# Multiplying the second gate row into the down projections instead of into the gathered rows

## The edit

GpSimd multiplies the gate row into the 16 expert down projections and the 4 chunks of the shared one, in SBUF, in place: nine experts ahead of the scatters, seven experts and the shared chunks behind them. TensorE waits for all 16 before the expert loop, and for the 4 before the shared down projection. In the tail ScalarE and GpSimd compute nothing any more; VectorE adds, for each tile, the shared product, then the two weighted gathered rows to `x_sb` in place.

```diff
--- before.py
+++ after.py
@@ -50,7 +50,7 @@
 UNROLL = 6
 
 SHARED_BANKS = (4, 5, 3, 1, 2, 0, 7, 6)
-POOL_TILES = 4
+FIRST_EXPERTS = 9
 
 
 
@@ -235,7 +235,7 @@
         dn_mm, y_ready = sem("dn_mm"), sem("y_ready")
         y_out = [sem("y_out0"), sem("y_out1")]
         got_y = [sem(f"got_y{n}") for n in range(TT)]
-        y0_ready, moe_ready, pool_out_ready = sem("y0_ready"), sem("moe_ready"), sem("pool_out_ready")
+        wd_scaled, sd_scaled = sem("wd_scaled"), sem("sd_scaled")
         out_ready, out_done = sem("out_ready"), sem("out_done")
         dve_chain, max_chain = sem("dve_chain"), sem("max_chain")
 
@@ -431,10 +431,7 @@
             load_rows(j + 2, 0)
 
             for t in range(TT):
-                if t < TT - POOL_TILES:
-                    sp.wait_ge(out_ready, t + 1)
-                else:
-                    sp.wait_ge(pool_out_ready, t - (TT - POOL_TILES) + 1)
+                sp.wait_ge(out_ready, t + 1)
                 sp.dma_start(out_t[:, t, :], x_sb[:, t, :]).then_inc(out_done, 16)
             sp.wait_ge(out_done, 16 * TT)
 
@@ -606,6 +603,14 @@
             pool.wait_ge(x_added, TT)
             pool.dma_start(wgu_sb[:, LATE:E, :], wgu[:, LATE:E, :]).then_inc(wgu_in, 16)
 
+            def scale_experts(first, stop):
+                for e in range(first, stop):
+                    nc.gpsimd.tensor_tensor(wd_sb[:, e, :], wd_sb[:, e, :], rows[:, 1, :], ALU.mult)\
+                        .then_inc(wd_scaled, 1)
+
+            pool.wait_ge(wd_in, 16)
+            scale_experts(0, FIRST_EXPERTS)
+
             pool.wait_ge(pos_ready, 1)
             pool.wait_ge(zero_out, 16 * KC)
             pool.wait_ge(h2_ready, TT)
@@ -615,6 +620,11 @@
                         out=rows_d, out_offset=bass.IndirectOffsetOnAxis(ap=pos[:, k, t:t + 1], axis=0),
                         in_=h2[:, t, :], in_offset=None).then_inc(rows_out, 16)
 
+            scale_experts(FIRST_EXPERTS, E)
+            pool.wait_ge(sd_in, 16)
+            for k in range(KC):
+                nc.gpsimd.tensor_tensor(sd_sb[:, k, :], sd_sb[:, k, :], rows[:, 1, :], ALU.mult).then_inc(sd_scaled, 1)
+
             pool.wait_ge(y_out[0], 16 * ((TILES + 1) // 2))
             pool.wait_ge(y_out[1], 16 * (TILES // 2))
 
@@ -624,13 +634,6 @@
                     nc.gpsimd.indirect_dma_start(
                         out=y_in[:, t, k, :], out_offset=None, in_=moe_d,
                         in_offset=bass.IndirectOffsetOnAxis(ap=pos[:, k, t:t + 1], axis=0)).then_inc(got_y[t], 16)
-
-            for t in range(TT - POOL_TILES, TT):
-                pool.wait_ge(moe_ready, t - (TT - POOL_TILES) + 1)
-                if t > TT - POOL_TILES:
-                    pool.wait_ge(pool_out_ready, t - (TT - POOL_TILES))
-                nc.gpsimd.tensor_tensor(x_sb[:, t, :], x_sb[:, t, :], y_in[:, t, 1, :], ALU.add)\
-                    .then_inc(pool_out_ready, 1)
 
         @block.scalar
         def _(act):
@@ -824,11 +827,6 @@
             j = TILES - 1
             copy_act(j, 0)
             copy_y(j, 0)
-
-            for t in range(TT):
-                act.wait_ge(got_y[t], 32)
-                y0 = y_in[:, t, 0, :]
-                nc.scalar.activation(y0, y0, ACT.Copy, scale=wcol[:, 0, t:t + 1]).then_inc(y0_ready, 1)
 
         @block.vector
         def _(dve):
@@ -1133,30 +1131,20 @@
             multiply(TILES - 1, 0)
 
 
-            for a in range(0, TT, 2):
-                done = [0, 0]
-                for n, t in enumerate((a, a + 1)):
-                    dve.wait_ge(y0_ready, t + 1)
-                    dve.wait_ge(s_down, t + 1)
-                    y = y_in[:, t]
-                    done[n] = later(V.scalar_tensor_tensor(out=y[:, 1, :], in0=y[:, 1, :],
-                                                           scalar=wcol[:, 1, t:t + 1], in1=ps[:, SHARED_BANKS[t], :],
-                                                           op0=ALU.mult, op1=ALU.add))
-                for n, t in enumerate((a, a + 1)):
-                    dve.wait_ge(dve_chain, done[n])
-                    done[n] = later(V.tensor_tensor(y_in[:, t, 1, :], y_in[:, t, 1, :], y_in[:, t, 0, :], ALU.add))
-                for n, t in enumerate((a, a + 1)):
-                    dve.wait_ge(dve_chain, done[n])
-                    ins = V.tensor_tensor(y_in[:, t, 1, :], y_in[:, t, 1, :], rows[:, 1, :], ALU.mult)
-                    if t >= TT - POOL_TILES:
-                        ins.then_inc(moe_ready, 1)
-                    else:
-                        done[n] = later(ins)
-                for n, t in enumerate((a, a + 1)):
-                    if t < TT - POOL_TILES:
-                        dve.wait_ge(dve_chain, done[n])
-                        V.tensor_tensor(x_sb[:, t, :], x_sb[:, t, :], y_in[:, t, 1, :], ALU.add)\
-                            .then_inc(out_ready, 1)
+            def add_shared(t):
+                dve.wait_ge(s_down, t + 1)
+                return later(V.tensor_tensor(x_sb[:, t, :], x_sb[:, t, :], ps[:, SHARED_BANKS[t], :], ALU.add))
+
+            def add_expert(t, k):
+                return V.scalar_tensor_tensor(out=x_sb[:, t, :], in0=y_in[:, t, k, :], scalar=wcol[:, k, t:t + 1],
+                                              in1=x_sb[:, t, :], op0=ALU.mult, op1=ALU.add)
+
+            for t in range(TT):
+                shared_done = add_shared(t)
+                dve.wait_ge(got_y[t], 32)
+                dve.wait_ge(dve_chain, shared_done)
+                link(add_expert(t, 0))
+                add_expert(t, 1).then_inc(out_ready, 1)
 
         @block.tensor
         def _(pe):
@@ -1528,7 +1516,7 @@
 
             pe.wait_ge(tile_ready, 1)
             pe.wait_ge(wgu_in, 16 * (NKV - 1))
-            pe.wait_ge(wd_in, 16)
+            pe.wait_ge(wd_scaled, E)
             transpose_x(0, 0, first=True)
             transpose_x(1, 1, first=True)
 
@@ -1582,7 +1570,7 @@
                 if KC - 1 in chunks:
                     last.then_inc(s_down, 1)
 
-            pe.wait_ge(sd_in, 16)
+            pe.wait_ge(sd_scaled, KC)
             e = expert_of(j + 2)
             shared_down(0, range(0, 2))
             transpose_act(j + 2, 0)
```

## What the kernel has to compute

```python
# x: 1024 x 512, after the attention half
h = _layernorm(x) * (1 + cb) + sb
shared_out = silu(h @ Sg.T) * (h @ Su.T) @ shared_w_down.T
# each token: its two best experts, weights w0 + w1 = 1
moe_out = w0 * expert_a(h) + w1 * expert_b(h)     # expert(h) = (silu(h @ G.T) * (h @ U.T)) @ w_down.T
x = x + gb * (moe_out + shared_out)
```

## Where the time went without the edit

| what | value |
|---|---|
| median of 3 runs | 722.59 us (719.37 to 727.42) |
| profiled execution, its own time | 727.43 us |
| its span in the trace | 725.9 us |
| TensorE matmul busy | 654.7 us (90%) |
| VectorE busy | 488.3 us (67%) |
| ScalarE busy | 363.2 us (50%) |
| GpSimd busy | 200.4 us (28%) |
| granted TensorE clock, mean | 0.958 of full speed |

### Its profile

The page is one execution under the profiler, slowest core; times in us unless marked ns, Lnnn a source line. Parts: engine busy times, 40 slices in busy tenths (PEclk is TensorE's granted clock), DMA queues, the critical chain, the costliest instruction groups (busy, mean ns, idle before and its releaser), DMA issues.

```text
span 725.9 us, 11166 instructions
## 1 busy us (share of the span) xinstructions
PE 654.7 (90%) x3165; PEld 301.8 (42%) x3166; DVE 488.3 (67%) x966; ACT 363.2 (50%) x461; POOL 200.4 (28%) x209
## 2 busy tenths in 40 slices
PE   3898999898999999999999999898899999999992
PEld 2562443333333333333333333243454566666540
DVE  6685579977899999989899895078331344444254
ACT  2542147665677767777677777735500133333211
POOL 4008999993101001010010100147034000000074
PEclk9998599988899999999999999999999999999997
DMA  8762121224323512236135320162224144445264
GB/s 322 317 163 73 32 57 53 81 74 176 97 74 126 196 26 93 73 104 213 28 95 181 117 118 16 45 237 69 116 88 173 44 145 144 144 144 159 87 204 143
DMA packets 38139, 88.03 MB, mean 121 GB/s; under 512 B 10016, under 2 KB 10656, under 8 KB 36064
## 3 DMA queue, kind: packets, MB, share of 16 engines
q1 hardware_dynamic: 26736, 49.40, 21.8%
q0 software_dynamic: 6912, 30.15, 12.2%
q10 hardware_dynamic: 4464, 8.13, 3.0%
HBM read 55.28 MB, written 32.11 MB: 120 GB/s over the span
## 4 chain that ended last, share of the span: by engine, by line
PE 64%; DVE 18%; DMA 6%; issue 6%; ACT 3%; POOL 2%; SPq 1%; DVEq 0%; POOLq 0%; ACTq 0%
PE ps L1166 22%; PE ps L1306 15%; PE ps L1347 14%; DVE mxh L936 13%; PE ps L1526 4%; PE ps L1500 2%; POOL wgu_sb L624 2%; DMA sgu_sb<-in_wqkv 2%; PE ps L1333 2%; PE ps L1172 1%; PE ps L1520 1%; DMA q_ring<-rt 1%; PE ps L1279 1%; ACT r L758 1%; DMA wgu_sb<-moe_d,pos 1%
## 5 line engine op out<-in xcount | busy, mean ns | idle before, releaser
L936 DVE TENSOR_REDUCE mxh<-ps 128x1 f32<-128x512 f32 x512 | 319.5, 681 | 57.9 <-PE ps L1306 51.8
L722 ACT ACTIVATE rx<-ps 128x1024 f32<-128x1024 f32 x256 | 250.6, 1022 | 106.4 <-PE ps L1333 105.7
L1306 PE MATMUL ps<-k_ring,q_ring 48*128 48x512 f32 x512 | 196.0, 473 | 17.6 <-DVE mxh L936 10.9
L1306 PEld LDWEIGHTS ps<-k_ring,q_ring 48*128 48x128 f32 x512 | 85.4, 193 | 194.5 <-DVE mxh L936 165.9
L1333 PE MATMUL ps<-q_ring,k_ring 50*128 50x512 f32 x512 | 154.5, 446 | 3.1 <-DMA q_ring<-rt 1.7
L1347 PE MATMUL ps<-rx,r 128*32 128x512 f32 x1024 | 140.7, 622 | 0.7 <-ACT rx L722 0.6
L568 POOL TENSOR_TENSOR r<-r (+1 forms) x16 | 20.4, 1273 | 270.3 <-DMA r<-inv_d 269.9
L1333 PEld LDWEIGHTS ps<-q_ring,k_ring 50*128 50x128 f32 x512 | 73.8, 192 | 18.6 <-ACT rx L722 11.6
L1109 DVE TENSOR_SCALAR r<-ps,mcol 128x128 f32<-128x128 f32 x124 | 42.2, 403 | 33.1 <-PE ps L1500 33.1
L1166 PE MATMUL ps<-wgu_sb,r 128*128 x248 | 59.0, 381 | 1.4 <-issue 1.4
L1166 PE MATMUL ps<-r,sgu_sb 128*128 128x512 f32 x128 | 58.2, 614 | 0.0
(11 more groups left out here) (193 smaller groups left out, 572.6 us busy)
## 6 DMA issues: line engine op xcount, KB each, us to landing
r<-rows_d SPq DMA_DIRECT2D x31, 256.0 KB, 2.9
moe_d<-r ACTq DMA_DIRECT2D x31, 256.0 KB, 2.1
rows_d<-c_bc POOLq DMA_DIRECT2D x3, 2560.0 KB, 13.1
wgu_sb<-in_wgu POOLq DMA_DIRECT2D x6, 1024.0 KB, 6.0
wgu_sb<-in_wmod SPq DMA_DIRECT2D x1, 4096.0 KB, 26.6
q_ring<-q_parts_d SPq DMA_DIRECT2D x32, 128.0 KB, 2.6
o_d<-r SPq DMA_DIRECT2D x16, 256.0 KB, 2.2
r<-in_wd SPq DMA_DIRECT2D x1, 4096.0 KB, 13.9
```

The costliest lines, as they stand in the source:

```text
L722: nc.scalar.activation(probs[:, (2 * s + i) % 4, :], ps[:, 2 * i:2 * i + 2, :].rearrange("p b n -> p (b n)"), ACT.Exp, scale=DH ** -0.5).t ...
L936: V.reduce_max(mxh[:, half, at:at + 1], bank, AX).then_inc(max_read, 1)
L1306: T.matmul(bank, q_ring[rows_, par, half, i, t * P:(t + 1) * P], k_ring[rows_, par, kh * HALF:(kh + 1) * HALF], start=True, stop=True)\
```

## Measured

Change in run time: +0.58%.

Over 20 runs each, the changed kernel takes 724.72 us (721.94 to 733.0) and the kernel before 721.28 us (716.8 to 727.42). The ratio is 1.0058 with a 95% interval of 1.004 to 1.0077: slower by about 4 us (3.4 us between the medians, 4.2 us by the ratio, which leaves out the changed kernel's run of 733.0 us, over 1.5% above its fastest), where a gain of 4.8 us was forecast.

A forecast was written before the change was run, and what follows sets the result against it. The prediction took the chain of waits ending in the last gather, and the tail work behind it, to bound the kernel. Sum: 722.6 - 4.8 (tail), with 0 for the expert loop, = 717.8 us; range 714.0 to 722.5.

The forecast's parts named there:

- The nine multiplications on GpSimd: Before the first scatter: nine multiplications take 12 us, inside GpSimd's 26.48 us of idle time, so they cost 0 us.
- The tail: After the last gather: only two scaled adds of about 0.75 us follow, last tile near 715.3 us, gain about 4.8 us.
- The work behind the last gather: In the tail: last tile ready near 715.3 us instead of 720.04 us, with the last gather landing at 713.59 us.
- The gathers: In the tail: paced by GpSimd's issue and left alone by the change.
- the end behind the last computed tile: After the last output tile: the output store behind it stays, with no gain counted there.
- The seven multiplications behind the last scatter: At expert loop entry: 9.4 us, to 565.1 us, before TensorE's wait at 565.96 us; likeliest cost 0 us.
- the rival by which it would have ended slower: Expert loop entry: seven multiplications at 2 us each, 4 us lost plus 3 us slower restart, about 725 us; no separate chance.

## Looking back

### Why the forecast failed

The change makes the kernel slower by 4 us (ratio 1.0058) because the loss in front of the expert loop, about 11 us, is larger than the gain at the end of the kernel, about 7 us.

**The nine multiplications on GpSimd were counted as free: this step failed.** The forecast saw that they fit into the 26 us in which GpSimd idled before the first scatter, and looked no further than GpSimd's own time; the only interference that it weighed was one that would have slowed GpSimd. They did fit. But they start while VectorE still has one layer norm shift to make, a 128x1 product of two SBUF tensors, and that one instruction was held for 10.43 us, until the batch ended. ScalarE's last normalised tile, TensorE's transposes and the routing all hang on it. TensorE first had other work, then idled for 5.98 us, and after it ran at a granted clock of 0.50, the lower level of 1.2 GHz, from 517 to 529 us; the stretch up to the first scatter grew from 27.06 to 37.84 us. That this is the cause was shown twice: with the shift written so that it reads one SBUF tensor and a per-partition scalar, and the multiplications left in place, the kernel took 715.19 us, 0.9897 of the kernel before; with the batch started behind the last shift it took 714.52 us, 0.9888. With the multiplications alone, on the old tail, the kernel took 733.6 us, 11.9 us too many. By the trace, TensorE's transposes of that last tile start 6.3 us later behind the issue of the last weight load than before (12.54 against 6.21 us), and from there to the first scatter, at the lower clock for more than half of it, it takes 4.45 us more (25.30 against 20.85); no run separates the two. With the one-tensor shift the granted clock stayed at 1.00 there.

The Trainium skill, page "SBUF — State Buffer", section "Who interferes with whom", has the rule: VectorE and GpSimd share a pair of SBUF ports under an exclusive lock, and a VectorE instruction with two SBUF inputs contends with a GpSimd instruction that reads SBUF, while one with at most one SBUF input does not, outside VectorE's two-port modes. The traces agree on both: 10.43 us for the two-input form, 0.21 us for the one-input form beside the same batch. The page speaks of the lock as held for one instruction; here the loser waited through what was left of nine back to back, 1.22 us each (11.02 / 9).

The kernel before already showed the hold: the same shift took 159 ns in the median of its eight tiles and 751 ns once, beside a single GpSimd addition, and both ended together (508.01 and 507.99 us).

**The tail, 4.8 us forecast: right in direction, wrong in its terms.** The work behind the last gather fell from 6.45 to 1.56 us, as forecast. Two things were put at nothing. The gathers, which the forecast took to be left alone, became slower: from the first one's issue to the last one's landing 24.94 us against 23.46 us, so that only 3.4 us of the tail were won. Several of the longer issues (1.36 and 1.45 us, most others 0.96 us) run beside VectorE's scaled adds, which now read two SBUF tensors each. But in the kernel before, where VectorE's additions and gate products beside the gathers read two SBUF tensors as well, all 16 issues took 0.95 to 1.00 us; and with the multiplications on the old tail one issue took 1.50 us. Why the gathers became slower stays open. And the end behind the last computed tile fell from 5.9 to 2.4 us, which the forecast took as fixed: in the kernel before, GpSimd's last residual addition ended at 720.04 us and its closing drain at 725.69 us, so that the program waited 3.6 us after its last store had landed. The change took that addition off GpSimd. A GpSimd addition of 128x1, put behind the last tile of the changed kernel, brought the waiting back (3.9 us): the end grew from 2.4 to 6.1 us, and the kernel took 729.29 us. With the new tail alone, without any of the multiplications, the kernel took 715.03 us, 6.7 us less than the kernel before; in the traces 3.25 us of that lie in the tail and 3.4 us at the end.

**The seven multiplications behind the last scatter, forecast to be met in time by TensorE: this held.** They took 8.60 us and ended at 571.14 us, and TensorE began the loop at 572.77 us, 1.6 us later (under 1 us was forecast); from the first scatter to the first gather the kernel took 154.85 us against 154.78 us.

The sum as it should have been: + 10.8 us before the first scatter, - 3.4 us in the tail, - 3.5 us at the end, together + 3.9 us; measured 1.0058, or 4.2 us of 721.28 us (3.4 us between the medians). The range ended at 722.5 us, and the time of 724.72 us lies above it; the rival by which it would have ended slower, at about 725 us by a late entry into the loop, was not what happened, and that its figure lies near the measured time is luck.

### What to carry to other kernels

Idle time of GpSimd was not free here because one instruction that VectorE had to do meanwhile read two SBUF tensors. Before filling such time with a batch, list VectorE's instructions in that stretch by their operands, and look for one whose longest time in the profile is several times its median. Move the batch behind the last such instruction, or write that one with a per-partition scalar; here either turned a loss of 0.6% into a gain of 1%. An operand in PSUM should do as well, though it was not tried for this instruction: in the kernel before, a 128x512 `scalar_tensor_tensor` of one PSUM and one SBUF tensor took 0.69 us inside a GpSimd addition (492.08 us) and 0.69 us outside one (488.56 us). And look at which engine reaches the closing barrier last: late work on GpSimd may cost more by its drain than by itself.

### What the runs showed of the hardware

- A VectorE instruction held by GpSimd got no turn between GpSimd's instructions: 128x1 elements took 10.43 to 10.44 us, in all three kernels where it met the batch, until the last of nine had ended. VectorE's instructions with one SBUF input (0.16 to 0.21 us) ran inside the same batch at their usual speed, and the batch itself took 11.02 to 11.06 us whether or not it met the two-input form.
- GpSimd's closing drain ended 5.65 us after its last addition in the kernel before, about 5.7 us after the small late addition (724.33 to 730.0 us), and 6.1 us after the last gather's issue in the changed kernel (718.68 to 724.8 us). There it was hidden behind the last output store, which landed at about 725.6 us.
